# A graph network's head rebuilt: one product per node tile, earlier table split, five units selected ahead

## Chip, cores, metric

One core of one Trainium2 chip runs the whole kernel. The metric is device time in microseconds (us). An engine's share of the span, its queue and its waits are read from one profiled execution.

## The reference

Two graph layers over 3125 nodes with 64 channels and 100000 edges sorted by destination. Only layer 0 touches this change. It projects each node with weights of its type (two types), so that every node has four rows h1 to h4, and sums messages over edges:

```
h1..h4 = x @ W[node_type] + b[node_type]           # four projections, 3125 x 64 each
w5e    = edge_feat @ W5[edge_type] + b5[edge_type]
num    = sum(h3[dst] * (h4[src] + w5e), -1)
score  = softmax(num[:, None] / 4, axis=-1)[:, 0]
out    = h1 + segment_sum(score[:, None] * (h2[src] + w5e), dst)
x      = layernorm(x + out)                         # then layer 1, and a second layernorm
```

## The kernel before

**Names.** Nodes are cut into NT = 25 tiles of NP = 125. Edges are cut into CHUNKS = 98 chunks `c` of 2 x 512, one half of the edge list per 64 channels. `H` holds the four projections in SBUF (h1, h2 and h4 interleaved, h3). `d_h24` is the copy of h2 and h4 in DRAM from which rows are fetched by source node.

**The head** does the following, each engine in its program's order.

- DVE and ACT count, for every node, the rows of the destination list that end before it (L1053 on DVE for the first 8 tiles, L659 on ACT for 17). DVE turns the counts into row numbers `row_i` (L1074). POOL then looks up 25 rows (L585), and DVE finds in them where each node's edges end (L1120).
- DVE builds `x_typed`, the features masked by node type, in two parts: the first FIRST = 750 nodes, then the rest (L1067). PE makes h2 and h4 tile by tile from them in a first pass (L826), ACT copies each bank to `H` (L664). In a second pass PE makes h3 and h1 (L833), with the nodes in another order, ACT copies again (L667).
- SP stores h2 and h4 to `d_h24` once the first pass is through (L434). POOL's gathers (L599) wait for that store.
- When all of `H` is there, it is split into three bf16 parts `table0` whose sum is the f32 value: ACT rounds (L670), DVE subtracts (L1165), ACT rounds (L673), DVE subtracts (L1167). The two subtractions stand late in DVE's program, behind the computation of `first_i` and `last_i`.
- POOL gathers the rows of AHEAD = 6 chunks, then injects: 25 indirect stores (L619) that put each node's h3 at its first edge in `d_inj`, on top of zeros that SP wrote (28 stores of 896 KB, L418, L445, L450). SP waits for all injections (`s_inj`), stores one corrected row (L489), loads the first two chunks' `inj` (L469), then x (L493). Only then does SP's loop over the chunks c = 2, 3, ... begin.

**Gather or select.** A chunk needs 8 gathers of 128 rows from POOL (both halves, 4 tiles). For a chunk in PICKED the last of the 4 tiles is selected on PE instead, so POOL does 6. Two picked chunks make a unit `u`. For a unit, SP broadcasts its list of source nodes to all partitions (`slots_of_unit(u)`, SLOTS = 4 buffers; `load_pick(u)` for u of 4 and more). DVE compares the list with each of the 25 node tiles (one-hot, `one_hot0`, L1178), PE multiplies the three table parts by each one-hot (`pick0`, L872, 25 x 3 matmuls of 512 columns a unit), ACT copies the result (L707). The tiles of all units form one row that is cut into PIECES: the first PICK_LEAD = 3 units are two pieces each and are done ahead of the loop, the rest is cut into pieces of 6 or 7 tiles, one a step.

**The loop of layer 0.** For each step c, PE does: one piece of selection, `project0` and `add_rows` of chunk c + 1 (L881, L854, L859), its `inj` turned (L894), the numerator of chunk c (L909), the difference (L854), the probabilities of c - 1 (L918) and the sums of c - 2 (L927). It starts with c = -1. DVE's program has AHEAD_PIECES + 1 calls of `one_hot0` ahead of its loop, and its loop starts, also at c = -1, with the mask of chunk 0, which PE's `project0` of chunk 0 waits for. Within `one_hot0`, the first tile of a unit waits for that unit's list. POOL's gather of chunk c waits for the difference of chunk c - 8 (RING = 8 row buffers).

```
for p in range(AHEAD_PIECES + 1):        # DVE, ahead of its loop
    one_hot0(p)
...
if k == 0:                               # in one_hot0, first tile of unit u
    dve.wait_ge(slots_in[u % SLOTS], 16 * (u // SLOTS + 1))
...
for c in range(2, CHUNKS):               # SP, after s_inj, the fix row, two inj loads, x
    for u in range(SLOTS, UNITS):
        if c == max(2, first_piece(u) - AHEAD_PIECES - 3):
            load_pick(u)
```

Of the kernel before, what the change touches and what calls it, by code (L numbers as in the profile page):

```python
# [23 lines left out]
N_NODES = 3125  # L24
# [24 lines left out]
AHEAD = 6  # L49
# [3 lines left out]
FIRST = 6 * NP  # L53
# [15 lines left out]
PICK_LEAD = 3  # L69
PICK_RING = 6  # L70
PICKED = sorted([*range(0, CHUNKS, 2), 13, 25, 37, 49, 61, 73, 85])
# [8 lines left out]
def gnn_program(nc, t, out):  # L80
# [3 lines left out]
    with ctx:  # L84
# [306 lines left out]
        def _(sp):  # L391
# [39 lines left out]
            of_node = d_h24.rearrange("(i p) c -> p i c", i=NT)  # L431
            sp.wait_ge(s_sel, NT)
            for a, b in ((0, WHOLE), (WHOLE, NP)):
                sp.dma_start(of_node[a:b], H[a:b, :, C:3 * C]).then_inc(s_h24, 16)  # L434
# [11 lines left out]
            sp.wait_ge(s_slots, 48)  # L446
            for u in range(SLOTS):
                sp.dma_start(slots_of_unit(u), rows_of_unit(u)).then_inc(slots_in[u], 16)
# [31 lines left out]
            sp.wait_ge(s_injzero, 16 * ZEROS)  # L480
            sp.dma_start(idx[:, RING:CHUNKS, :], all_idx[:, RING:CHUNKS, :]).then_inc(s_idx[1], 16)

            def load_pick(u):
                sp.wait_ge(hot_ready[0], last_piece(u - SLOTS) + 1)
                sp.dma_start(slots_of_unit(u), rows_of_unit(u)).then_inc(slots_in[u % SLOTS], 16)

# [8 lines left out]
            for c in range(2, CHUNKS):  # L495
                s, r = c % 2, c // 2
                for u in range(SLOTS, UNITS):
# [70 lines left out]
        def _(pool):  # L568
# [4 lines left out]
            pool.iota(pick_i[:, :], pattern=[[NP, NT]], base=0, channel_multiplier=1).then_inc(s_iota, 1)  # L573
# [38 lines left out]
            pool.wait_ge(s_h24, 32)  # L612
# [39 lines left out]
        def _(act):  # L652
# [9 lines left out]
            for i in range(NT):  # L662
                act.wait_ge(s_proj, i + 1)
                act.activation(H[:, i, C:3 * C], bank[i % 4][0:NP, 0:2 * C], ACT.Copy).then_inc(s_sel, 1)  # L664
            for i in range(NT):
                act.wait_ge(s_proj, NT + i + 1)
                act.activation(H[:, i, :].rearrange("p (q c) -> p q c", q=4)[:, 0::3, :],  # L667
                               bank[(NT + i) % 4][0:NP, 0:2 * C].rearrange("p (q c) -> p q c", q=2), ACT.Copy).then_inc(s_sel, 1)
            act.wait_ge(s_sel, 2 * NT)
# [147 lines left out]
        def _(pe):  # L817

            pe.wait_ge(s_w24, 32)
            for i in range(NT):  # L820
# [651 lines left out]
```

## Time and profile before

| | |
|---|---|
| median of 3 timed runs | 1814.88 us (1814.51 to 1814.94) |
| the profiled execution's own time | 1812.94 us |
| its span | 1811.1 us |
| PE busy | 1628.9 us, 90% |
| DVE busy | 1626.9 us, 90% |
| POOL busy | 1317.6 us, 73% |
| ACT busy | 792.6 us, 44% |
| bytes moved | 322.18 MB, 178 GB/s in the mean |

The execution's time is the span plus what lies around it. Busy shares are means over stages: the head (to about 149 us), the loop of layer 0 (to about 958 us), and layer 1. In the timeline a row says when an instruction or a run of like ones began, how long it took, and in brackets how long its engine had idled before it and what ended that. Rows named SPq are DMAs that SP issues; their length is the time to issue, not to land.

### The profile page before, as it was taken

To read this page: it belongs to the slowest core of one execution; us is meant where nothing else is said; L and a number is where in the kernel's file an instruction comes from. 1 tells how busy PE (TensorE), PEld (TensorE's weight loads), DVE (VectorE), ACT (ScalarE), POOL (GpSimd) and SP (SyncE) were. 2 spreads that over 40 slices of the span, in tenths; PEclk is the share of its full clock that TensorE was granted. 3 is DMA by queue.
4 is the path that set the end of the run, shared out by engine and by line. 5 is a ranking of instruction groups with operands and counts; after the bars stand their busy time and mean duration, and the time that the engine had idled before them with its cause. 6 is when DMAs were issued, how large, how long until landed. Compare 5 with 4: busy or idle time off the path is not lost.

```text
span 1811.1 us, 28657 instructions
## 1 busy us (share of the span) xinstructions
PE 1628.9 (90%) x8720; PEld 1031.5 (57%) x8720; DVE 1626.9 (90%) x3313; ACT 792.6 (44%) x1508; POOL 1317.6 (73%) x1377
## 2 busy tenths in 40 slices
PE   6599999999999999999860799999999999999946
PEld 6545666666666666666550455555555555555535
DVE  6645999999999999999977599999999999999975
ACT  4202333333333333333331366666666666666641
POOL 6777777777777777777755677777777777777744
PEclk9799999999999999999975899999999999999965
DMA  9975666666666666666652266555566655555541
GB/s 313 378 200 150 175 180 174 181 174 180 176 178 175 179 176 178 177 176 179 183 144 67 69 185 187 187 185 186 185 186 183 188 184 184 184 184 184 179 136 49
DMA packets 216628, 322.18 MB, mean 178 GB/s; under 512 B 62017, under 2 KB 124026, under 8 KB 216347
## 3 DMA queue, kind: packets, MB, share of 16 engines
q1 hardware_dynamic: 128556, 147.55, 27.6%
q0 software_dynamic: 44016, 70.01, 16.8%
q10 hardware_dynamic: 43904, 102.79, 15.0%
q8 instruction: 71, 1.16, 0.3%
q14 instruction: 81, 0.66, 0.1%
HBM read 186.93 MB, written 133.22 MB: 177 GB/s over the span
## 4 chain that ended last, share of the span: by engine, by line
PE 41%; POOL 40%; issue 13%; DVE 2%; DMA 2%; ACT 1%; SPq 0%; ACTq 0%; DVEq 0%; POOLq 0%
POOL rows L609 31%; PE wide L872 21%; PE wide L881 4%; POOL block L599 4%; PE wide L854 4%; PE bank L927 2%; PE bank L909 2%; PE bank L894 2%; PE bank L918 2%; POOL block L585 2%; POOL rows L599 1%; POOL typed L629 1%; POOL d_inj L619 1%; PE wide L859 1%; PE wide L1019 1%
## 5 line engine op out<-in xcount | busy, mean ns | idle before, releaser
L609 POOL DMA_INDIRECT rows<-d_x,idx x588 | 557.2, 948 | 186.3 <-issue 178.9
L599 POOL DMA_INDIRECT block<-d_h,idx x496 | 480.7, 969 | 151.2 <-issue 150.6
L970 PE MATMUL wide<-late,ntype_i 125*128 125x512 bf16 x975 | 220.9, 382 | 49.7 <-DVE ntype_i L1318 49.7
L872 PE MATMUL wide<-late,typed 125*128 125x512 bf16 x728 | 220.1, 384 | 19.1 <-DVE late L1178 18.9
L970 PE MATMUL wide<-edge_lists,ntype_i 125*128 125x512 bf16 x936 | 209.9, 379 | 0.0
L599 POOL DMA_INDIRECT rows<-d_h,idx x176 | 168.4, 957 | 53.6 <-issue 53.3
L872 PE MATMUL wide<-edge_lists,typed 125*128 125x512 bf16 x672 | 199.9, 379 | 0.0
L970 PEld LDWEIGHTS wide<-late,ntype_i 125*128 125x128 bf16 x975 | 96.2, 99 | 156.2 <-DVE ntype_i L1318 50.1
L981 PE MATMUL wide<-ident,block 128*128 128x128 f32 x784 | 142.1, 307 | 38.6 <-DVE block L1358 28.1
L1205 DVE TENSOR_TENSOR_SCAN h3d<-keep,h3d,bank 128x512 f32<-128x512 bf16 x98 | 124.9, 1275 | 31.8 <-PE bank L894 20.4
L696 ACT ACTIVATE q_sb<-wide 128x512 f32<-128x512 f32 x98 | 58.4, 596 | 216.2 <-PE wide L859 135.4
L970 PEld LDWEIGHTS wide<-edge_lists,ntype_i 125*128 125x128 bf16 x936 | 91.8, 98 | 100.2
L776 ACT ACTIVATE bank<-prob_wide 128x512 f32<-128x512 f32 x98 | 59.0, 602 | 205.2 <-DVE block L1358 202.5
L981 PEld LDWEIGHTS wide<-ident,block 128*128 128x128 f32 x784 | 110.6, 209 | 62.4 <-DVE block L1358 45.5
L872 PE MATMUL wide<-late,ntype_i 125*128 125x512 bf16 x364 | 139.5, 383 | 0.0
L690 ACT ACTIVATE keep_late<-keep 128x512 bf16<-128x512 bf16 x98 | 61.7, 630 | 165.7 <-DVE run L1235 165.7
L1178 DVE TENSOR_SCALAR late<-msg,pick_of 125x512 bf16<-125x512 f16 x364 | 115.2, 381 | 16.8 <-PE wide L872 16.8
L1333 DVE TENSOR_TENSOR_SCAN h3d<-bank,h3d,keep 128x511 f32<-128x511 f32 x98 | 125.5, 1281 | 3.5
L1235 DVE TENSOR_TENSOR_SCAN run<-keep_late,run,bank 128x512 f32<-128x512 bf16 x98 | 125.5, 1280 | 3.5
L872 PEld LDWEIGHTS wide<-late,typed 125*128 125x128 bf16 x728 | 72.3, 100 | 97.0 <-issue 22.6
L872 PE MATMUL wide<-edge_lists,ntype_i 125*128 125x512 bf16 x336 | 127.3, 379 | 0.0
L1353 DVE TENSOR_TENSOR_SCAN block<-bank,block 128x512 f32<-128x512 f32 x98 | 124.3, 1268 | 1.4 <-ACT bank L776 1.4
(227 smaller groups left out, 3395.1 us busy)
## 6 DMA issues: line engine op xcount, KB each, us to landing
d_run<-block ACTq DMA_DIRECT2D x98, 512.0 KB
d_inj<-zeros SPq DMA_DIRECT2D x28, 896.0 KB, 15.6
inj<-d_inj SPq DMA_DIRECT2D x98, 256.0 KB
d_run<-stage ACTq DMA_DIRECT2D x98, 256.0 KB
feat<-in_ea16x3T SPq DMA_DIRECT2D x196, 96.0 KB
types<-d_type SPq DMA_DIRECT2D x196, 64.0 KB
keep<-d_keep SPq DMA_DIRECT2D x196, 64.0 KB
keep<-d_pen SPq DMA_DIRECT2D x196, 64.0 KB
```

The source lines that it names most:

```text
L599: pool.indirect_dma_start(out=ring[c % RING][:, j, h, :], out_offset=None, in_=d_h24, in_offset=bass.IndirectOffsetOnAxis(ap=idx[:, c, at: ...
L609: pool.indirect_dma_start(out=rows1[c % RING1][:, j, h, :], out_offset=None, in_=d_x1, in_offset=bass.IndirectOffsetOnAxis(ap=idx[:, c, at ...
L854: ins = pe.matmul(q_sum[s][:, j:CH:TILES], rows[j][:, which:4 * C:2], ident[:, :], is_transpose=True, start=False, stop=True, skip_group_c ...
L872: ins = pe.matmul(p_pick[s][:, 0:cols], table0[n][:, k, :], hot0[b][:, k - b * KT, 0:cols], start=(k == 0 and n == 0), stop=(k == NT - 1 a ...
L881: pe.matmul(q_sum[s], w5[:, :], featm[s][:, :], start=True, stop=True)
L970: ins = pe.matmul(p_hot[s], table[q][:, SPLIT * k:SPLIT * (k + 1), :].rearrange("p b c -> p (b c)"), hot[s][:, k, :], start=(k == 0 and q ...
L981: ins = pe.matmul(p_out1[:, q * CH + j * P:q * CH + (j + 1) * P], src[:, j:CH:TILES], ident[:, :], is_transpose=True, start=True, stop=True)
L1178: ins = dve.tensor_scalar(hot0[b][:, k - b * KT, 0:cols], pick_slots[u % SLOTS][0:NP, 0:cols], pick_of[:, k:k + 1], None, ALU.is_equal)
L1205: dve.tensor_tensor_scan(h3d[s][:, :], keep[s][:, :], p_inj[:, :], h3d[1 - s][:, CH - 1:CH], ALU.mult, ALU.add).then_inc(h3_ready[s], 1)
L1235: dve.tensor_tensor_scan(run[s][:, :], keep_late[s][:, :], p_prob[:, :], run[1 - s][:, CH - 1:CH], ALU.mult, ALU.add).then_inc(run_ready[s ...
L1333: dve.tensor_tensor_scan(before[s][:, 1:CH], p_m[c % 3][:, 0:CH - 1], keep[s][:, 1:CH], before[s][:, 0:1], ALU.max, ALU.add).then_inc(befo ...
L1353: dve.tensor_tensor_scan(run_s[s][:, :], p_decay[:, :], expm[s][:, :], run_s[1 - s][:, CH - 1:CH], ALU.mult, ALU.add).then_inc(s_run[s], 1)
```

## The change

PICKED gets six more odd chunks (79, 87, 89, 91, 93, 95), 62 entries in 31 units instead of 56 in 28; PICK_LEAD goes from 3 to 5, AHEAD from 6 to 8. The typed features are stored tile by tile in the order that the second pass used (node = p * 25 + i), so one product of 256 columns per tile gives all four projections, and the second pass goes. The store to `d_h24` is cut into three parts. The lists of units 0 to 3 are loaded ahead of the weights and most zeros, and `load_pick` is also called for unit 4 ahead of the wait for the zeros. `row_i` is made available in three parts. The table split's subtractions move ahead in DVE's program.

```diff
-AHEAD = 6
+AHEAD = 8
-FIRST = 6 * NP
+FIRST = 6
-PICK_LEAD = 3
+PICK_LEAD = 5
-PICKED = sorted([*range(0, CHUNKS, 2), 13, 25, 37, 49, 61, 73, 85])
+PICKED = sorted([*range(0, CHUNKS, 2), 13, 25, 37, 49, 61, 73, 79, 85, 87, 89, 91, 93, 95])
@@ SP @@
-            of_node = d_h24.rearrange("(i p) c -> p i c", i=NT)
-            sp.wait_ge(s_sel, NT)
-            for a, b in ((0, WHOLE), (WHOLE, NP)):
-                sp.dma_start(of_node[a:b], H[a:b, :, C:3 * C]).then_inc(s_h24, 16)
+            of_node = d_h24.rearrange("(p i) c -> p i c", i=NT)
+            for i, k in ((0, 10), (10, 19), (19, NT)):
+                sp.wait_ge(s_sel, k)
+                for a, b in ((0, WHOLE), (WHOLE, NP)):
+                    sp.dma_start(of_node[a:b, i:k, :], H[a:b, i:k, C:3 * C]).then_inc(s_h24, 16)
+            sp.wait_ge(s_slots, 48)
+            for u in range(SLOTS):
+                sp.dma_start(slots_of_unit(u), rows_of_unit(u)).then_inc(slots_in[u], 16)
...
-            sp.wait_ge(s_slots, 48)
-            for u in range(SLOTS):
-                sp.dma_start(slots_of_unit(u), rows_of_unit(u)).then_inc(slots_in[u], 16)
...
+            for u in range(SLOTS, PICK_LEAD):
+                load_pick(u)
             sp.wait_ge(s_injzero, 16 * ZEROS)
...
-                for u in range(SLOTS, UNITS):
+                for u in range(max(SLOTS, PICK_LEAD), UNITS):
                     if c == max(2, first_piece(u) - AHEAD_PIECES - 3):
                         load_pick(u)
@@ POOL @@
-            pool.iota(pick_i[:, :], pattern=[[NP, NT]], base=0, channel_multiplier=1).then_inc(s_iota, 1)
+            pool.iota(pick_i[:, :], pattern=[[1, NT]], base=0, channel_multiplier=NT).then_inc(s_iota, 1)
...
-            pool.wait_ge(s_row_i, 1)
             for i in range(NT):
+                if i in (0, 4, NT_DVE):
+                    pool.wait_ge(s_row_i, min(i, NT_DVE) // 4 + 1)
...
-            pool.wait_ge(s_h24, 32)
+            pool.wait_ge(s_h24, 16 * 6)
@@ ACT @@
-                act.activation(H[:, i, C:3 * C], bank[i % 4][0:NP, 0:2 * C], ACT.Copy).then_inc(s_sel, 1)
-            for i in range(NT):
...
+                act.activation(H[:, i, :], bank[i % 4][0:NP, 0:4 * C], ACT.Copy).then_inc(s_sel, 1)
@@ PE @@
+            pe.wait_ge(s_w31, 64)
             for i in range(NT):
...
-                    ins = pe.matmul(bank[i % 4][0:NP, 0:2 * C], x_typed[k][:, i * NP:(i + 1) * NP], w_nodes[:, k, C:3 * C],
+                    ins = pe.matmul(bank[i % 4][0:NP, 0:4 * C], x_typed[k][:, i * NP:(i + 1) * NP], w_nodes[:, k, :],
...
-            for i in range(NT):
-                pe.wait_ge(s_sel, NT + i - 3)
-                for k in range(2):
-                    ins = pe.matmul(bank[(NT + i) % 4][0:NP, 0:2 * C], x_typed[k][:, i:N_NODES:NT],
...
@@ DVE @@
+            then(dve.memset(row_i[:, :], 0))
...
                 if i % 4 == 3:
                     then(ins)
-            then(dve.memset(row_i[:, :], 0))
+                    dve.tensor_copy(row_i[0:NP, i - 3:i + 1], full_rows[:, i - 3:i + 1]).then_inc(s_row_i, 1)
...
-                    dve.scalar_tensor_tensor(x_typed[k][:, a:b], ntype_i[:, a:b], float(k), xT[:, a:b], ALU.is_equal, ALU.mult).then_inc(s_typed, 1)
+                    to = x_typed[k][:, a * NP:b * NP].rearrange("c (i p) -> c i p", p=NP)
+                    of_type, of_x = (src.rearrange("c (p i) -> c i p", i=NT)[:, a:b, :] for src in (ntype_i, xT))
+                    dve.scalar_tensor_tensor(to, of_type, float(k), of_x, ALU.is_equal, ALU.mult).then_inc(s_typed, 1)
...
-            dve.tensor_copy(row_i[0:NP, :], full_rows[:, :]).then_inc(s_row_i, 1)
-            typed_features(FIRST, N_NODES)
+            dve.tensor_copy(row_i[0:NP, NT_DVE:NT], full_rows[:, NT_DVE:NT]).then_inc(s_row_i, 1)
+            typed_features(FIRST, NT)
...
             for i in range(NT):
+                if i == BOUNDS[3]:
+                    dve.wait_ge(s_rounded, 1)
+                    dve.tensor_tensor(by_table(left0), H_by_table, by_table(table0[0]), ALU.subtract).then_inc(s_left, 1)
...
             dve.wait_ge(s_mbcol, 1)
+            dve.wait_ge(s_rounded, 2)
+            dve.tensor_tensor(table0[2], left0, table0[1], ALU.subtract).then_inc(s_left, 1)
...
-            dve.wait_ge(s_rounded, 1)
-            dve.tensor_tensor(by_table(left0), H_by_table, by_table(table0[0]), ALU.subtract).then_inc(s_left, 1)
-            dve.wait_ge(s_rounded, 2)
-            dve.tensor_tensor(table0[2], left0, table0[1], ALU.subtract).then_inc(s_left, 1)
```

## Rows read from the trace of the kernel before

**Rows 1.** Table of stretches: us, busy PE PEld DVE ACT POOL, PEclk, DMA, GB/s.
```profile
149.00:153.00 4.00, 4.00 (x12) 1.46 (x11) 3.57 (x7) 0.00 (x0) 3.08 (x4) 0.50 0.84 218
300.00:850.00 550.00, 550.00 (x3202) 360.57 (x3200) 529.36 (x1197) 196.15 (x408) 417.41 (x436) 1.00 0.63 177
```

**Rows 2.** Timeline, POOL: start, length (us), line, operation, target<-source [idle before].
```profile
16.89 3.23 POOL L585 DMA_INDIRECT block<-in_dst,row_i  x1 [11.35 <-DVE row_i L1074]
52.25 0.94 POOL L599 DMA_INDIRECT rows<-d_h,idx  x1 [0.30 <-issue]
73.47 4.06 POOL L599 DMA_INDIRECT block<-d_h,idx  x1 [0.31 <-issue]
80.33 3.63 POOL L599 DMA_INDIRECT block<-d_h,idx  x1 [0.30 <-issue]
110.48 1.00 POOL L619 DMA_INDIRECT d_inj<-H,first_i  x1 [0.31 <-issue]
141.17 0.97 POOL L619 DMA_INDIRECT d_inj<-H,first_i  x1 [0.30 <-issue]
936.93 0.94 POOL L599 DMA_INDIRECT rows<-d_h,idx  x1 [0.30 <-issue]
```

**Rows 3.** The timeline, PE, layer 0.
```profile
87.23 1.01 PE L872 MATMUL wide<-late,typed 125*128 125x512 bf16 x2 [18.90 <-DVE late L1178]
890.11 1.12 PE L881 MATMUL wide<-featm,w 128*128 128x512 f32 x2 [0.94 <-DVE featm L1196]
896.14 1.12 PE L881 MATMUL wide<-featm,w 128*128 128x512 f32 x2 [0.72 <-DVE featm L1196]
922.32 1.13 PE L854 MATMUL wide<-ident,block 128*128 128x128 f32 x4 [4.35 <-DMA block<-d_h,idx]
927.73 1.29 PE L881 MATMUL wide<-featm,w 128*128 128x512 f32 x2
```

**Rows 4.** Chain that ended last, by time: start, length (us), what.
```profile
145.03 3.10 DMA inj<-d_inj
149.29 6.65 PE wide L872 x21
191.08 4.54 PE wide L872 x21
199.36 4.53 PE wide L872 x21
```

**Rows 5.** Groups by form, PE: xcount | busy us, mean ns | idle before.
```profile
L826 PE MATMUL bank<-w_nodes,typed 65*125 65x128 f32 x100 | 22.0, 420 | 16.3 <-DVE typed L1067 16.3
```

**Rows 6.** The timeline, PE, the kernel's last stage.
```profile
1776.79 0.62 PE L1019 MATMUL wide<-typed,ident 125*125 125x64 f32 x2
1777.21 0.62 PE L1020 MATMUL wide<-wm,feat 65*125 65x64 f32 x2
```

**Rows 7.** Groups by form, DVE, the first 66 us.
```profile
L1067 DVE SCALAR_TENSOR_TENSOR typed<-ntype_i,late 65x750 f32<-65x750 int32 x2 | 1.8, 933 | 0.0
L1067 DVE SCALAR_TENSOR_TENSOR typed<-ntype_i,late 65x2375 f32<-65x2375 int32 x2 | 5.2, 2622 | 0.0
L1108 DVE SCALAR_TENSOR_TENSOR stage<-stage,q_sb 98x128 f32<-98x128 f32 x2 | 0.8, 416 | 0.1
L1111 DVE SCALAR_TENSOR_TENSOR msg<-stage,stage 98x256 f16<-98x256 f32 x1 | 0.4, 426 | 0.0
```

**Rows 8.** Timeline, SP's queue; the length is the time to issue.
```profile
38.65 5.31 SPq L434 DMA_DIRECT2D d_h<-H  x2
143.38 0.23 SPq L489 DMA_DIRECT2D d_inj<-fix  x1
146.27 0.37 SPq L485 DMA_DIRECT2D msg<-d_pick  x1
```

**Rows 9.** The timeline, DVE, around the loop's start.
```profile
151.98 2.10 DVE L1178 TENSOR_SCALAR edge_lists<-msg,pick_of 125x512 bf16<-125x512 f16 x7
161.46 0.75 DVE L1196 SCALAR_TENSOR_TENSOR featm<-types,type_of_row,feat 128x512 f32<-128x512 bf16 x1 [1.66 <-DMA feat<-in_ea16x3T]
```

More of the change, by code:

```diff
@@ L478, in _ @@
                 load_keep(c, 0, halves(c))
-            sp.wait_ge(s_injzero, 16 * ZEROS)
-            sp.dma_start(idx[:, RING:CHUNKS, :], all_idx[:, RING:CHUNKS, :]).then_inc(s_idx[1], 16)
             def load_pick(u):
@@ L485, in load_pick @@
                 sp.dma_start(slots_of_unit(u), rows_of_unit(u)).then_inc(slots_in[u % SLOTS], 16)
+            for u in range(SLOTS, PICK_LEAD):
+                load_pick(u)
+            sp.wait_ge(s_injzero, 16 * ZEROS)
+            sp.dma_start(idx[:, RING:CHUNKS, :], all_idx[:, RING:CHUNKS, :]).then_inc(s_idx[1], 16)
             sp.wait_ge(s_fix_row, 1)
@@ L663, in _ @@
                 act.wait_ge(s_proj, i + 1)
-                act.activation(H[:, i, C:3 * C], bank[i % 4][0:NP, 0:2 * C], ACT.Copy).then_inc(s_sel, 1)
-            for i in range(NT):
[L666 to L669, printed above, removed]
+                act.activation(H[:, i, :], bank[i % 4][0:NP, 0:4 * C], ACT.Copy).then_inc(s_sel, 1)
+            act.wait_ge(s_sel, NT)
             act.activation(by_table(table0[0]), H_by_table, ACT.Copy).then_inc(s_rounded, 1)
@@ L819, in _ @@
             pe.wait_ge(s_w24, 32)
+            pe.wait_ge(s_w31, 64)
             for i in range(NT):
-                if i * NP in (0, FIRST):
+                if i in (0, FIRST):
                     pe.wait_ge(s_typed, 4 if i else 2)
@@ L825, in _ @@
                 for k in range(2):
-                    ins = pe.matmul(bank[i % 4][0:NP, 0:2 * C], x_typed[k][:, i * NP:(i + 1) * NP], w_nodes[:, k, C:3 * C],
+                    ins = pe.matmul(bank[i % 4][0:NP, 0:4 * C], x_typed[k][:, i * NP:(i + 1) * NP], w_nodes[:, k, :],
                                     start=(k == 0), stop=(k == 1))
                 ins.then_inc(s_proj, 1)
-            pe.wait_ge(s_w31, 64)
-            for i in range(NT):
-                pe.wait_ge(s_sel, NT + i - 3)
-                for k in range(2):
-                    ins = pe.matmul(bank[(NT + i) % 4][0:NP, 0:2 * C], x_typed[k][:, i:N_NODES:NT],
-                                    w_nodes[:, k, :].rearrange("p (q c) -> p q c", q=4)[:, 0::3, :], start=(k == 0), stop=(k == 1))
-                ins.then_inc(s_proj, 1)
-            pe.wait_ge(s_sel, 2 * NT)
+            pe.wait_ge(s_sel, NT)
             pe.wait_ge(s_const, 16 * 5)
@@ L1300, in _ @@
                     one_hot(u, half)
-            dve.wait_ge(s_sel, 2 * NT)
+            dve.wait_ge(s_sel, NT)
             dve.wait_ge(s_fixed, 32)
```

## Prediction

> **What bounds the kernel now.** I read the profile from the busy shares inward: which engine never rests, where that ends, and what holds the first step back. In the table of stretches the long middle of layer 0 shows PE busy for 550.00 of 550 us at full granted clock [rows 1]. POOL has no gap either: row lookups from 16.89, the first gather at 52.25, the injections from 110.48, the last gather at 936.93 [rows 2]. Both engines are full, so the question is which of them ends the layer. The PE timeline answers it: from the loop's start to the last selection piece (c = 89) it works without a pause; after it PE waits 0.94 us for DVE at 890.11 and 4.35 us for gathered rows at 922.32, and the step c = 95 begins at 927.73 [rows 3]. So POOL ends the layer, but only just: without its waits, the five steps c = 90 to 94 at the 6.03 us of the steps at 890.11 and 896.14, where DVE sets the pace, would have put c = 95 at 890.1 + 5 x 6.03 = 920.3. POOL's lateness is worth some 7 us, not more. What follows c = 95 (the drain, layer 1) is not touched by the change. My measure is therefore the start of step c = 95.
>
> One step of the loop is 8.28 us: 4.53 of it 21 selection matmuls (7 tiles of 3, 0.647 a tile), 3.75 the rest [rows 4]. The loop began at 149.29, and its first piece took 6.65 instead of 4.53 [rows 4]: PE had stood still, and from 149 to 153 us it was granted half its clock, 1.2 GHz [rows 1].
>
> **The change part by part.**
>
> *More selection.* 31 units instead of 28 are 775 tiles instead of 700: 75 x 0.647 = 48.5 us more on PE. 12 gathers leave POOL, 12 x 1.248 = 15.0 us (1.248 is 110.48 - 52.25 = 58.23 less two stalls of 3.12 and 2.69, over 42 gathers [rows 2]). Of the tiles, 125 instead of 75 stand ahead of the loop and 650 instead of 625 in it, over 95 pieces instead of 91; one piece stands at c = -1 in both. From the loop's start to the end of c = 93: 643 x 0.647 + 94 x 3.75 = 416.1 + 352.5 = 768.6. The last piece has one tile, so c = 93 runs at DVE's 6.03 rather than PE's 4.4: +1.7; then a wait for DVE as at 890.11, +0.9; then c = 94, 6.0. Step c = 95 thus begins 777.2 after the loop's start; before it was 927.73 - 149.29 = 778.4. **From the loop's start on, the change gains 1.2 us**: what POOL no longer costs, the extra tiles take. All else is decided by when the loop starts.
>
> *One product per tile.* 25 tiles took 22.0 us of PE [rows 5], 0.86 a tile, four instructions of 0.21. Now 256 columns stream against a weight block instead of 128. At the end of the kernel, matmuls of 125 weight columns and only 64 streamed columns start 0.42 per two, 1776.79 to 1777.21 [rows 6]: the same 0.21. So something other than the columns sets the pace there, and I take 0.86 a tile; the upper bound is 1.71, if the pace doubles with the columns. The second pass of 25 tiles goes; all of H is there after one.
>
> *Features read with a stride.* The two products that build the typed features now read both inputs 100 bytes apart. No row shows that. The nearest: a two-input operation that reads one input 32 bytes apart takes 0.416 for 128 elements, where a contiguous one takes 0.426 for 256 [rows 7]. With the fixed part of 0.15 (from 0.933 for 750 and 2.622 for 2375 elements, 1.04 ns each [rows 7]) that is 2.05 ns each, double. So the first pair takes 3.4 instead of 1.9, the second 10.0 instead of 5.2: 6.3 us more on DVE, if the doubling holds; nothing, if not. I take the doubling. PE then starts at 17.7, has its first six tiles by 22.9, waits to 27.7 for the second pair, and ends 19 tiles later near 46 (some 2 us of that for the low clock after a pause, as in the loop's first piece [rows 1, 4]). SP, whose list stores wait for DVE operations queued behind those products, reaches the table stores 3 to 6 us later than the 38.65 of before [rows 8].
>
> *Table in DRAM (G).* Lookups start near 7 instead of 16.89, so POOL is through them at 43 to 48 instead of 52.25. It then waits for the last of the six stores, issued near 46.6, plus some 3.4 (the injected rows need 3.10 from issue to landing [rows 4]): G = 50, bounds 43 (free strides, lookups alone) and 55.
>
> *Eight chunks ahead and the injections.* 56 gathers instead of 42 now stand before the injections: 69.9 us. The table split's two DVE subtractions, moved earlier, still fall into this stretch; before they stretched one gather each to 4.06 and 3.63 [rows 2]. S = 5.8, at best 0. Injections take 24 x 1.279 = 30.7 and SP's fix store follows 2.2 after the last one starts (141.17 to 143.38 [rows 2, 8]). t = 50 + 69.9 + 5.8 + 30.7 + 2.2 = 158.6, against 143.38. Off this path: PE's 125 tiles start near 73 instead of 87.23 [rows 3] and end by 157, hidden before t.
>
> *A wait that is not written as one.* DVE builds eleven pieces of one-hots before its loop, PE selects the eleventh at c = -1. The eleventh piece is now the first of unit 5. SP preloads the lists of units 0 to 3 and, by the new loop, of unit 4. Unit 5's list is still issued at c = 2, behind the wait for all injections, the fix store, two injection loads and the load of x. Before, the piece in that place belonged to unit 3, whose list was there. On the queue of before that issue slot is 146.27, 2.9 after the fix store at 143.38 [rows 8]. Queued behind DVE's wait: the mask of chunk 0, thus PE's first projection, thus the loop. The landing has no row. Low bound: 3.1 after issue like the injection load [rows 4], L = 6.0 after t. High: the features issued just behind landed at 161.46 [rows 9], L = 18.1. I take 10, nearer the injection load, with the load of all of x just ahead. Then 7 one-hots 2.1 [rows 9], a piece on a PE that stood still 6.65 [rows 4], half the fixed step 1.9, 0.2 of signalling. The loop starts at 158.6 + 10 + 10.9 = 179.5; it started at 149.29, of which 2.1 was the slow first piece, which now lies ahead of the loop and is counted there.
>
> The Trainium skill (DMA: Bandwidth & Descriptors, Queues, rings and completion order) says that each DMA engine takes the descriptors of a queue's ring in their order. By it the list cannot pass the x load where they share an engine, which agrees with the late landing at 161.46; the sum keeps the bounds above.
>
> *Sum.* 179.5 - 149.29 = +30.2, less 1.2: **+29.0**. The profiled execution took 1812.94 (span 1811.1 and 1.84 around it): 1842. The median of the three timed runs stands 1.9 above that execution; the sum stays on the execution's own time.
>
> **The rivals.**
>
> *Free strides.* If DVE reads 100 bytes apart at 1.04 ns, H is whole at 38.3, G = 47.5, S = 2.7: t = 153.0, +23.4, so 1836; with L = 6 and G = 45, 1830. For it: nothing but the lack of a row. Against it: the doubling at 32 bytes [rows 7].
>
> *The list costs nothing.* If unit 5's list landed before PE ends its 125 tiles, the loop would start with the injections, 5.9 after t: 164.5, +14.0, 1827, and with free strides 1821. Against it: the order in the SP program.
>
> *POOL is the bound, and the end comes sooner.* POOL never pauses [rows 2], and the change takes 15.0 us of gathers from it and starts it 2 to 7 earlier; if that set the end, 1791 to 1796. Its place is the step c = 95, its price 17 to 22 us; it decides only if PE's loop starts before 133, so that PE is through before POOL. With 56 gathers and the injections ahead of it, that would need G near 24.
>
> *Columns are paid for.* If a tile costs 0.86 x 2 = 1.71, H is whole at 60, G = 64, +43, 1856. The Trainium skill (TensorE: Matmul & The Clock Gate, Back-to-back issue gap) has the gap between matmuls grow with the streamed columns, which by itself gives the 1.71; 64 and 128 columns at one pace [rows 5, 6] speak against it here.
>
> *Nothing changes.* If the head gains just what the tiles cost (loop start at 150), 1813; needs G near 42 and no list wait.
>
> **How the numbers follow.** Forecast 1842 (L from 6 to 14: 1838 to 1846; L = 18: 1850): 0.54. Free strides 0.22. List free 0.09. Columns 0.06. POOL the bound 0.05. Nothing changes 0.04. The range 1826 to 1852 leaves out the last three and half of the free list, about 0.19. A measurement of this kernel tells 0.2% (3.6 us) from no change: faster 0.05, same 0.04, slower 0.91.
>
> **What would show it.** Right: a single typed-feature pair of 10 us; PE pausing inside the projection; tiles still 0.86 apart; DVE idle before the first one-hot of unit 5 until a DMA lands some 10 us after SP's fix store; PE idle until then; the loop starting near 180 and running 8.28 a step; POOL pausing before chunk 8 and no PE waits for rows near the end. Wrong: a loop start before 160, or PE waiting for rows at the end.

## The result and the profile after

The changed kernel takes 1859.75 us (median of 8 runs, 1858.72 to 1862.06), the kernel before 1813.68 beside it: a ratio of 1.0255, 95% interval 1.0244 to 1.0266. The forecast was 1842 within 1826 to 1852. The direction was right, the size was not. The profiled execution took 1861.41 (span 1859.6), 48.5 us more than the one before the change.

First the head, as a chain from engine to engine. Timelines of the changed kernel, one fence for each engine (start, length in us, line, operation, target<-source, idle before and what ended it): DVE's feature pairs, PE's product, ACT's last copy of it, SP's table stores and POOL's first row lookup and first gather.

```profile
14.17 3.00 DVE L1064 SCALAR_TENSOR_TENSOR typed<-ntype_i,late 65x750 f32<-65x750 int32 x2
17.52 9.02 DVE L1064 SCALAR_TENSOR_TENSOR typed<-ntype_i,late 65x2375 f32<-65x2375 int32 x2
```

```profile
17.31 43.00 PE L827 MATMUL bank<-w_nodes,typed 65*125 65x256 f32 x100 [17.31 <-DVE typed L1064]
```

```profile
60.35 0.38 ACT L668 ACTIVATE H<-bank 125x256 f32<-125x256 f32 x1 [1.32 <-PE bank L827]
```

```profile
39.75 21.85 SPq L435 DMA_DIRECT2D d_h<-H  x6
```

```profile
7.13 1.11 POOL L589 DMA_INDIRECT block<-in_dst,row_i  x1 [1.58 <-DVE row_i L1052]
64.22 3.92 POOL L603 DMA_INDIRECT rows<-d_h,idx  x1 [16.15 <-DMA d_h<-H]
139.50 1.00 POOL L623 DMA_INDIRECT d_inj<-H,first_i  x1 [0.30 <-issue]
```

The product has 100 instructions of 0.43 us, 1.71 a tile, where [rows 5] had 0.86 for half the columns. PE never pauses in it: the second feature pair ends at 26.54, 1.0 us before the slow product asks for it with its seventh tile. SP's six stores stretch over 21.85 us because each waits for tiles, and POOL, through with its lookups at 48, stands 16.15 us until the table is in DRAM. In [rows 2] the first gather came at 52.25; here at 64.22.

Then the way from the fix store to the loop, as the chain that ended last gives it (start, length, what):

```profile
172.38 1.06 DMA d_inj<-fix
...
174.33 0.33 SPq L496
174.70 9.53 DMA msg<-d_pick
184.26 1.94 DVE late L1176 x7
186.24 6.03 PE wide L866 x21
...
194.14 4.53 PE wide L866 x21
```

The fix store (143.38 in [rows 8]) goes out at 172.38. Behind it SP issues two injection loads, x and only then the list of unit 5, which lands 9.53 us after its issue; DVE has stood 27.05 us for it. The loop starts at 194.14 instead of 149.29 [rows 4]: +44.85 of the 48.5.

The rest, PE's timeline at the end of layer 0 (the projections that begin a step):

```profile
960.14 1.12 PE L875 MATMUL wide<-featm,w 128*128 128x512 f32 x2 [0.18 <-DVE featm L1194]
966.16 1.13 PE L875 MATMUL wide<-featm,w 128*128 128x512 f32 x2 [0.71 <-DVE featm L1194]
974.21 2.07 PE L875 MATMUL wide<-featm,w 128*128 128x512 f32 x2 [2.74 <-DVE featm L1194]
```

The last is step c = 95, 780.07 after the loop's start against 778.4 before. The waits for gathered rows of [rows 3] are gone, a wait of 2.74 for DVE stands in their place (DVE had itself waited 1.58 for a load of edge features). Step c = 95 comes 46.5 later than before, and the other 2.0 come behind it.

### The profile page after: what moved, and what is told of

It reads as the page before. It is cut to its first block, busy times and chain, and to the rows that moved or that the text cites. A ratio compares the mean times of both kernels' runs of the same rounds, so it can differ in the third digit from the quotient of the medians.

```text
span 1859.6 us, 29004 instructions
## 1 busy us (share of the span) xinstructions
PE 1651.7 (89%) x8857; PEld 1022.5 (55%) x8857; DVE 1657.0 (89%) x3390; ACT 792.8 (43%) x1495; POOL 1315.8 (71%) x1365
## 4 chain that ended last, share of the span: by engine, by line
PE 46%; POOL 36%; issue 12%; DMA 3%; DVE 2%; ACT 1%; SPq 0%; ACTq 0%; DVEq 0%; POOLq 0%
POOL rows L613 30%; PE wide L866 23%; PE wide L875 4%; PE wide L848 4%; PE bank L921 2%; PE bank L903 2%; PE bank L827 2%; PE bank L912 2%; PE bank L888 2%; POOL block L603 2%; PE wide L853 1%; POOL typed L633 1%; POOL d_inj L623 1%; POOL rows L603 1%; PE wide L1013 1%
## 5 line engine op out<-in xcount | busy, mean ns | idle before, releaser
L603 POOL DMA_INDIRECT block<-d_h,idx x486 | 468.2, 963 | 148.2 <-issue 147.9
L866 PE MATMUL wide<-late,typed 125*128 125x512 bf16 x806 | 242.0, 382 | 26.2 <-DVE late L1176 26.2
L964 PE MATMUL wide<-late,ntype_i 125*128 125x512 bf16 x975 | 220.7, 382 | 49.8 <-DVE ntype_i L1316 49.8
L603 POOL DMA_INDIRECT rows<-d_h,idx x174 | 172.2, 990 | 99.7 <-issue 52.5
L866 PE MATMUL wide<-edge_lists,typed 125*128 125x512 bf16 x744 | 221.3, 379 | 0.0
L964 PE MATMUL wide<-edge_lists,ntype_i 125*128 125x512 bf16 x936 | 209.9, 379 | 0.0
L1176 DVE TENSOR_SCALAR late<-msg,pick_of 125x512 bf16<-125x512 f16 x403 | 127.8, 382 | 48.1 <-DMA msg<-d_pick 27.0
L866 PE MATMUL wide<-late,ntype_i 125*128 125x512 bf16 x403 | 153.7, 381 | 0.0
L866 PEld LDWEIGHTS wide<-late,typed 125*128 125x128 bf16 x806 | 79.6, 99 | 112.1 <-DVE late L1176 17.2
L866 PE MATMUL wide<-edge_lists,ntype_i 125*128 125x512 bf16 x372 | 140.9, 379 | 0.0
L1176 DVE TENSOR_SCALAR edge_lists<-msg,pick_of 125x512 bf16<-125x512 f16 x372 | 117.9, 381 | 14.4 <-PE wide L866 14.3
L975 PE MATMUL wide<-ident,block 128*128 128x128 f32 x784 | 115.4, 291 | 10.4 <-DVE block L1351 5.3
```

The lines of the kernel that those rows point to most:

```text
L603: pool.indirect_dma_start(out=ring[c % RING][:, j, h, :], out_offset=None, in_=d_h24, in_offset=bass.IndirectOffsetOnAxis(ap=idx[:, c, at: ...
L866: ins = pe.matmul(p_pick[s][:, 0:cols], table0[n][:, k, :], hot0[b][:, k - b * KT, 0:cols], start=(k == 0 and n == 0), stop=(k == NT - 1 a ...
L964: ins = pe.matmul(p_hot[s], table[q][:, SPLIT * k:SPLIT * (k + 1), :].rearrange("p b c -> p (b c)"), hot[s][:, k, :], start=(k == 0 and q ...
L975: ins = pe.matmul(p_out1[:, q * CH + j * P:q * CH + (j + 1) * P], src[:, j:CH:TILES], ident[:, :], is_transpose=True, start=True, stop=True)
L1176: ins = dve.tensor_scalar(hot0[b][:, k - b * KT, 0:cols], pick_slots[u % SLOTS][0:NP, 0:cols], pick_of[:, k:k + 1], None, ALU.is_equal)
```

## Experiments

Differences are taken against 1859.75 for the changed kernel and the median of the kernel before in the same runs (1813.2 to 1815.2).

### 1. The list of unit 5 loaded early

```diff
-            for u in range(SLOTS, PICK_LEAD):
+            for u in range(SLOTS, PICK_LEAD + 1):
                 load_pick(u)
-                for u in range(max(SLOTS, PICK_LEAD), UNITS):
+                for u in range(max(SLOTS, PICK_LEAD + 1), UNITS):
```

> The list of unit 5 is issued together with that of unit 4, ahead of SP's wait for the injections; nothing else is changed. My theory (the list wait is on the path): DVE no longer idles 27.05 us before the first one-hot of unit 5, the loop starts some 5.9 us after the fix store at 172.4 (as before the change), so near 178 instead of 194.1, and the time falls by about 16 us to 1844. Rival (the list only hides another wait that ends as late): the loop still starts near 194 and the time stays within 2 us of 1860.

1842.23 us, ratio 1.0161 (1.0144 to 1.0178): 17.5 less. DVE's row in that place, timeline:

```profile
163.41 2.15 DVE L1176 TENSOR_SCALAR late<-msg,pick_of 125x512 bf16<-125x512 f16 x7 [4.77 <-PE wide L866]
```

It waits for PE's buffer now, not for a DMA, and starts 21 us sooner. PE's timeline where it turns the injected rows, the last thing ahead of the loop's start as counted here:

```profile
177.54 0.66 PE L888 MATMUL bank<-ident,inj 128*128 128x128 f32 x4 [0.51 <-DMA inj<-d_inj]
```

So the loop starts at 178, as expected, and step c = 95 begins at 957.16, 17.05 sooner. The list wait was on the path. The wait of 0.51 says how close the next bound lies: PE, with its 125 tiles, comes to this point only half a microsecond ahead of the injections.

### 2. Two passes of 128 columns again

```diff
-  pe.matmul(bank[i % 4][0:NP, 0:4 * C], x_typed[k][:, i * NP:(i + 1) * NP], w_nodes[:, k, :], ...)
+  pe.matmul(bank[i % 4][0:NP, 0:2 * C], x_typed[k][:, i * NP:(i + 1) * NP], w_nodes[:, k, C:3 * C], ...)
...
+  # a second loop over the tiles for columns 0:C and 3C:4C, as before the change
```

> The product of 256 columns is cut in two passes of 128 columns again, the table's columns first; the strided features, the early lookups, the split stores and all else stay as in the changed kernel. Theory 'columns' (an instruction costs by its streamed columns: 0.21 us for 128, 0.43 for 256) and theory 'block' (below) both give tiles 0.86 us apart in the first pass, held up by the second feature pair (ends at 26.5), the table's columns whole at 43, the first gather near 48 instead of 64.2, and the loop and the end about 16 us sooner: 1844. Rival (something else delays the table, such as the stride of the stores or the lookups): the first gather stays past 55 and the time falls by less than 8 us.

1850.01 us, ratio 1.0198 (1.0181 to 1.0215): 9.7 less, not 16. PE's timeline, then POOL's:

```profile
17.70 5.46 PE L831 MATMUL bank<-w_nodes,typed 65*125 65x128 f32 x24 [17.70 <-DVE typed L1074]
26.94 16.57 PE L831 MATMUL bank<-w_nodes,typed 65*125 65x128 f32 x76 [3.78 <-DVE typed L1074]
```

```profile
50.82 0.94 POOL L603 DMA_INDIRECT rows<-d_h,idx  x1 [2.43 <-DMA d_h<-H]
75.29 0.94 POOL L603 DMA_INDIRECT block<-d_h,idx  x1 [7.31 <-DVE end L1134]
```

With 0.86 a tile PE does wait for the second pair (3.78 us) and the first gather starts at 50.82: the forecast had 50. But 14 gathers later POOL stands 7.31 us. Chunk 2 goes to a buffer that held the looked-up rows, and DVE reads the last of these behind the table split's first subtraction, which the change moved ahead of them and which here waits 21.45 us for both passes. That is a second hidden wait of the change; in the changed kernel it is covered, since its gathers are later. From the first gather to the first injection it is 79.2 us here and 75.3 in the changed kernel, so the wait costs 3.9 net of the other stalls of both; with a first gather 2.8 later than this run's expectation it makes up the 6 us that are missing.

### 3. What a product costs

Three runs ask why a tile took 1.71. The first widens the stationary block:

```diff
+                cols = NP if i in (FIRST - 1, NT - 1) else P
-                    ... x_typed[k][:, i * NP:(i + 1) * NP], w_nodes[:, k, :],
+                    ... x_typed[k][:, i * NP:i * NP + cols], w_nodes[:, k, :],
```

> One product of 256 columns as in the changed kernel, but the stationary block has 128 columns (the tile's 125 and the first 3 of the next, whose results nobody reads) in 23 of the 25 tiles. Theory 'columns': nothing changes, 1.71 us a tile, 1860. Theory 'block' (the projection in the loop streams 512 f32 columns against a block of 128 in the same 0.43 us an instruction that 256 columns take here against 125, so the narrow block is what doubles the price): 0.86 a tile, H whole near 45 instead of 60.7, the first gather near 48.5 and the time some 15 us lower, 1845.

1858.48 us, ratio 1.0247 (1.0230 to 1.0264), a tile still 1.7: the block is not it. The second puts products by themselves ahead of the head's:

```diff
+            for block, width in ((NP, 512), (NP, 256), (NP, 192), (NP, 128), (NP, 64), (NP, 32), (P, 512), ...):
+                for n in range(15):
+                    pe.matmul(bank[n % 4][0:block, 0:width], x_typed[n % 2][:, n % 5 * NP:n % 5 * NP + block], both[:, 0:width], ...)
```

> Ahead of the product PE runs 16 groups of 15 f32 products whose results nobody reads, with stationary blocks of 125, 128, 96 and 64 columns and 32 to 512 streamed columns; so the head starts later by their time, and the time itself tells nothing. What is read is the time of one product by block and width at full granted clock. Theory 'columns': 8 cycles for each streamed column with every block (0.43 us a product of 128 columns, 0.85 of 256, 1.71 of 512), with no floor at 64. Theory 'block': a block of 128 columns takes half of that. A floor set by the weight load, as I had read it from two rows before the change, would show as one price for 32, 64 and 128 columns.

Groups by form (rows*block, rows x streamed columns, instructions | busy us, mean ns; two instructions make a product, and the busy time over the count is the pace):

```profile
L826 PE MATMUL bank<-w_nodes,typed 65*128 65x512 f32 x30 | 25.9, 1066 | 0.0
L826 PE MATMUL bank<-w_nodes,typed 65*128 65x256 f32 x30 | 13.0, 634 | 0.0
L826 PE MATMUL bank<-w_nodes,typed 65*125 65x256 f32 x30 | 13.0, 631 | 0.0
L826 PE MATMUL bank<-w_nodes,typed 65*125 65x192 f32 x30 | 9.8, 524 | 0.0
L826 PE MATMUL bank<-w_nodes,typed 65*125 65x128 f32 x30 | 6.6, 417 | 0.0
L826 PE MATMUL bank<-w_nodes,typed 65*125 65x64 f32 x30 | 6.4, 412 | 0.0
L826 PE MATMUL bank<-w_nodes,typed 65*125 65x32 f32 x30 | 6.5, 395 | 0.0
```

An instruction takes 0.22 for 32, 64 and 128 columns, then 0.33 for 192, 0.43 for 256, 0.86 for 512. So the flat price that I had read from [rows 5, 6] is there, but it ends at 128 columns, just where the kernel before stood. Both theories missed: there is a floor, and the block does nothing. The loop's projection stayed unexplained, 512 columns in 0.43 an instruction (the 0.86 of x2 in the chain above). The third run varies the rows and repeats the block:

```diff
+            for rows, width, still in ((P, 512, 0), (P, 256, 0), (P, 128, 0), (96, 512, 0), (65, 512, 0), (64, 512, 0), (32, 512, 0), ...):
+                for n in range(15):
+                    pe.matmul(bank[n % 4][:, 0:width], other[0 if still else n % 4][0:rows, :], zeros[0:rows, 0:width], ...)
```

> Ahead of the product PE runs groups of 15 f32 products whose results nobody reads, all with blocks of 128 columns: 128, 96, 65, 64 and 32 rows with 512 streamed columns; 128 and 65 rows with 512, 256 and 128, once with a new block for each product and once with the same one. The time itself tells nothing; the time of one product does. Open: the loop's projection takes 0.86 us for 512 columns and 128 rows, where the probe before gave 1.73 for 512 columns and 65 rows. If the rows set it, 128 rows take 0.86 and 65 take 1.73; if a repeated block does, the groups with the same block take 0.86 whatever the rows; if neither, all take 1.73 and the difference lies elsewhere.

```profile
L828 PE MATMUL bank<-zeros 65*128 65x512 f32 x60 | 26.1, 593 | 0.0
L828 PE MATMUL bank<-zeros 32*128 32x512 f32 x30 | 24.5, 1008 | 0.0
L840 PE MATMUL bank<-w_nodes,typed 65*125 65x256 f32 x100 | 21.7, 379 | 0.0
L828 PE MATMUL bank<-zeros 128*128 128x256 f32 x60 | 13.3, 379 | 0.0
L828 PE MATMUL bank<-zeros 128*128 128x128 f32 x60 | 7.0, 275 | 0.0
```

The third of these rows is the surprise: it is the head's own product, unchanged, and it took 21.7 us instead of 43.0, because of what PE had done before. New or repeated block made no difference, nor did 128 or 65 rows: 0.43 us for 512 columns. The table of stretches (us from and to, length, PE busy and instructions, granted clock, DMA share, GB/s) shows the first 128-row products get faster as they run, the clock fall from 1.00 (2.4 GHz) to 0.50 (1.2 GHz) soon after the group with 32 rows begins at 87.06, and 1.00 again in the group of 128 rows that follows from 111.48:

```profile
23.60:27.00 3.40, 3.39 (x4) 1.00 1.02 424
27.00:30.40 3.40, 3.40 (x9) 1.00 1.01 416
86.00:88.00 2.00, 2.00 (x5) 1.00 0.00 0
90.00:92.00 2.00, 2.00 (x4) 0.50 0.00 0
116.00:120.00 4.00, 4.00 (x11) 1.00 0.00 0
```

So the suspicion is the clock: 1.2 GHz in the head's product of the changed kernel, whose stretch has 1.00 in the clock column. In the first of these rows an instruction takes about twice what it takes in the second, both under 1.00; I read a 1.00 ahead of the first change on record as no reading.

### 4. Products on zeros ahead, with a pause left

```diff
+            pe.wait_ge(s_zeros, 1)
+            for n in range(14):
+                pe.matmul(bank[n % 4][:, :], zeros[:, 8 * P:9 * P], zeros[:, 0:CH], start=True, stop=True)
             pe.wait_ge(s_w24, 32)
```

The same lines were added to the changed kernel, to the kernel before, and to the changed kernel with the early list.

> The changed kernel with 14 f32 products of 128 rows and 512 columns on zeros ahead of the head's product, in time in which PE had nothing to do; their results are not read. The probe before showed one and the same instruction (65x256 f32) at 0.43 us after an idle PE and at 0.217 after such products. Theory 'half clock' (the head's product ran at 1.2 GHz, though the clock column of the stretch says 1.00): the tile takes 0.87 us instead of 1.71, the second feature pair (ends at 26.5) holds PE, H is whole near 43, the first gather starts near 50 and the time falls by 14 us to 1846. Theory 'columns' (256 columns cost 1.71 a tile whatever PE did before): nothing changes, 1860.

> The kernel before with the same 14 products ahead. Half-clock theory: both passes run at half their time (0.47 us a tile instead of 0.88 and 0.94), PE is through with them near 40 instead of 62; but the row lookups still end at 52.25 and the loop still starts near 149, so the time stays within 2 us of 1813. Rival (PE's passes are on the path of the kernel before): the time falls by more than 5 us.

> The changed kernel with both: the products ahead and unit 5's list loaded early. If the two causes stand side by side, the gains add up, 17.5 and 14: 1828, with the loop starting near 164. Rival (with both gone, PE's 125 tiles ahead of the loop become the bound): they start near 73 and take 81, so they would end near 155 and not bind; if they bind, the time stays over 1833.

1860.32 us (1.0254, 1.0239 to 1.0269), 1814.70 (1.0001, 0.9992 to 1.0010) and 1842.23 (1.0155, 1.0140 to 1.0170): the products changed none of the times. Stretches and PE's timeline of the first:

```profile
19.00:22.00 3.00, 3.00 (x10) 0.57 1.11 281
22.00:40.00 18.00, 17.62 (x42) 0.50 1.02 415
```

```profile
17.73 8.92 PE L830 MATMUL bank<-w_nodes,typed 65*125 65x256 f32 x24 [1.19 <-DVE typed L1067]
```

PE paused 1.19 us for the features, began the product at the higher level, and fell to 0.50 near 19.4 (0.57 in the mean from 19 to 22), while the product ran. From there a tile takes 1.71 under a clock of 0.50, on record this time: the pace of the changed kernel. In the third run the pause was 0.63 us and the first six tiles took 5.42 us, the higher pace; then PE stood 3.98 us for the second feature pair, and the other 19 tiles took 1.73 each. In the kernel before PE paused 1.13 us within its first pass, and then ran like this:

```profile
25.00:30.00 5.00, 5.00 (x25) 0.50 1.02 419
```

These are 25 instructions of 128 columns in 5 us, under 0.50 on record. It is the pace of [rows 5], which thus ran at the lower level. What the higher level would give to the changed kernel, none of the three shows.

### 5. Without a pause

17 products instead of 14, and the features in three pairs, so that PE need not wait for them. The two go together: the third run above shows what a wait for the second pair does.

```diff
+SECOND = 15
-            typed_features(FIRST, NT)
+            typed_features(FIRST, SECOND)
+            typed_features(SECOND, NT)
```

> The changed kernel with 17 products on zeros ahead (not 14) and the features built in three pairs of 6, 9 and 10 tiles, so that PE has no pause before or inside the head's product. With 14 products there was a pause of 1.19 us, the granted clock fell to 0.50 at the start of the product, and the tile stayed at 1.71. Theory 'half clock': without the pause PE stays at 2.4 GHz, a tile takes 0.87, H is whole near 41, the first gather starts with the end of the lookups near 52 instead of 64.2, the fix store near 160, and the time falls by 12 us to 1848. Rival (the clock falls in this product anyway, or the tile costs 1.71 at either level): 1860.

> The run before with unit 5's list loaded early too. If the slow product and the list wait are the two misses of the sum and stand side by side, the time falls by 12 and 17.5 to 1830, the loop starting near 166: what is left over the 1813 of before is the 14 gathers more ahead of the injections (17.5). Rival (another wait takes over): over 1838.

1846.40 us (1.0174, 1.0159 to 1.0190), 13.4 less than the changed kernel; with the early list 1829.23 (1.0084, 1.0068 to 1.0099), 30.5 less: the two causes add up (17.5 + 13.4 = 30.9). The first run's PE, stretch, POOL and SP:

```profile
2.80 16.49 PE L822 MATMUL bank<-zeros 128*128 128x512 f32 x34 [2.80 <-DVE zeros L1044]
19.13 21.75 PE L831 MATMUL bank<-w_nodes,typed 65*125 65x256 f32 x100
```

```profile
19.00:40.00 21.00, 21.00 (x98) 1.00 1.02 389
```

```profile
52.65 0.94 POOL L604 DMA_INDIRECT rows<-d_h,idx  x1 [5.85 <-DMA d_h<-H]
```

```profile
158.63 0.24 SPq L493 DMA_DIRECT2D d_inj<-fix  x1
```

0.87 a tile, the first gather at 52.65, the fix store at 158.63; the forecast had 50 and 158.6. That the fix store agrees to a tenth is luck: the first gather is 2.7 late, and the gathers with their stalls take 73.2 instead of 75.7.

### 6. The parts alone

The kernel before with the early lookups alone (`row_i` in three parts, as in the change), the kernel before with the selection alone (62 entries, lead of five, eight chunks ahead, unit 4's list early), and the changed kernel with the selection set back:

```diff
-AHEAD = 8
+AHEAD = 6
-PICK_LEAD = 5
+PICK_LEAD = 3
-PICKED = sorted([*range(0, CHUNKS, 2), 13, 25, 37, 49, 61, 73, 79, 85, 87, 89, 91, 93, 95])
+PICKED = sorted([*range(0, CHUNKS, 2), 13, 25, 37, 49, 61, 73, 85])
```

> The kernel before with one part of the change alone: the row lookups begin after the first four rows are counted, not after all 25. My theory: lookups start near 7 instead of 16.9, are through by 44, and the first gather waits for the table's two stores (issued from 38.65) to near 47 instead of 52.25; the injections, the fix store and the loop start some 5 us sooner (near 144), POOL's late end goes with it, and the time falls by about 5 us, 1808. Rival (the early lookups meet DVE's feature products and stretch, or the head has another wait that ends as late): the loop still starts near 149 and the time stays within 2 us of 1813.

> The kernel before with the other part alone: 62 selected entries, five units and eight chunks ahead, unit 4's list loaded early and unit 5's not, as in the change; the head stays two passes with its lookups at 16.9. My theory, with the measured terms: first gather at 52.25, 56 gathers 69.9, stalls 5.8, injections 30.7 and 2.2, so the fix store at 160.9 instead of 143.4; list wait 11.9 as in the changed kernel and 9.9 from it to the loop: start near 183, +34, and 1.6 more in the loop: 1848. Rival (the gathers that POOL no longer makes pay for the larger lead): the time stays within 5 us of 1813.

> The changed kernel with its selection set back to 56 entries, three units and six chunks ahead, so that only the rebuilt head is left. My theory: the first gather stays at 64.2 (table whole at 60.7), 42 gathers 52.4, stalls 6.5, injections 30.7 and 2.2: fix store near 156 instead of 143.4, no list wait, the loop starts 5.9 later near 162 and the time rises by 12.6 us to 1826. If this and the selection alone add up, they should give the 46 us of the whole change: +12.6 and +35. Rival (the head costs nothing by itself, the lead of five units alone makes it late): within 3 us of 1813.

Lookups alone: 1815.96 (1.0009, 0.9997 to 1.0020), nothing. Selection alone: 1849.47 (1.0193, 1.0178 to 1.0209), +35. Head alone: 1829.36 (1.0086, 1.0070 to 1.0101), +15. The two halves make 50, the change 46. POOL's timeline of the head alone shows where the 4 overlap:

```profile
126.10 0.99 POOL L623 DMA_INDIRECT d_inj<-H,first_i  x1 [4.22 <-DMA d_inj<-zeros]
```

With six chunks ahead the injections wait 4.22 us for the zero fill. With eight, POOL is still gathering at that time, and in the changed kernel the injections follow the gathers without a wait (139.50, above). POOL's timeline with the early lookups alone:

```profile
51.18 0.94 POOL L600 DMA_INDIRECT rows<-d_h,idx  x1 [9.27 <-DMA d_h<-H]
112.06 0.99 POOL L620 DMA_INDIRECT d_inj<-H,first_i  x1 [3.21 <-DMA d_inj<-zeros]
```

POOL is through with the lookups 9 us before the table has landed, and then waits for the zero fill. The early lookups only let it wait elsewhere.

The rebuilt head alone, with the three feature pairs and the products ahead, 14 and then 17:

> Only the rebuilt head (56 entries, three units, six chunks ahead as before the change), with the products ahead of it and the features built in three pairs of 6, 9 and 10 tiles, so that PE need not wait. By my terms: H whole near 39, first gather near 46.5 instead of 52.25, 42 gathers 52.4, stalls 4, injections and fix store 33: fix store near 136, loop near 142 instead of 149.3, and 1807: the one candidate that would beat the kernel before. Rival (something else in the head ends as late, such as the zero fill that the injections wait for, or lookups slowed by the features): the loop starts at 148 or later and the time is no lower than 1812.

> The rebuilt head alone, as in the run with three pairs before it, whose executions fell into two groups (1816 to 1820 and 1829 to 1833), but with 17 products. Theory 'half clock': the two groups are the two clock levels in the head's product, decided by the pause of 0.62 us ahead of it; without the pause all executions lie at 1816, with the fix store near 144 as in the kernel before, whose lookups and zero fill end as late. Rival (the groups come from something else): both groups are seen again.

With 14, ahead of a pause of 0.62 us, the eleven executions fall into two groups: four at 1815.67 to 1820.34, seven at 1828.77 to 1833.12, and the second is where the head alone was without products. The profiled execution is of the first group, its product took 21.82 us. The granted clock, as a mean over each execution, parts the same groups: 0.940 to 0.943 in the first, 0.932 to 0.934 in the second. With 17 products all eleven lie at 1813.26 to 1817.62, ratio 1.0005 (0.9996 to 1.0014). So the +15 of the head is the clock in its product. At the higher clock it is as good as the old head and no better; POOL's and PE's timelines say why:

```profile
110.94 1.00 POOL L624 DMA_INDIRECT d_inj<-H,first_i  x1 [4.72 <-DMA d_inj<-zeros]
```

```profile
148.22 1.11 PE L892 MATMUL bank<-ident,inj 128*128 128x128 f32 x4 [19.35 <-DMA inj<-d_inj]
```

The injections wait for the zero fill to about where they began in [rows 2].

### 7. Two candidates

PE's 19 us ahead of that row are free, so more selection was put there: the last kernel, six chunks ahead, with five units ahead and 60 entries, and with four units and 58, the next unit's list early in both.

```diff
-PICK_LEAD = 3
+PICK_LEAD = 5
-PICKED = sorted([*range(0, CHUNKS, 2), 13, 25, 37, 49, 61, 73, 85])
+PICKED = sorted([*range(0, CHUNKS, 2), 13, 25, 37, 49, 61, 73, 79, 85, 89, 93, 95])
```

> A candidate that uses what the runs showed: the rebuilt head with PE kept busy ahead of it and three feature pairs, six chunks ahead (the gathers ahead of the injections cost the loop's start), but five units selected ahead with unit 5's list loaded early, and 60 entries. In the rebuilt head alone PE stood idle from 121 to 148; the 50 tiles more ahead of the loop fill that, PE ends them near 153 and the loop starts near 160 instead of 149. In it are 7 tiles fewer than before the change, POOL makes 4 gathers fewer (5 us). By PE step c = 95 comes near 920, by POOL near 923, instead of 927.7: some 4.5 us less, 1809. Rival (POOL's end was not what its gathers cost, or DVE's one-hots bind): no lower than 1814.

> The same with four units ahead (unit 4's list loaded early) and 58 entries: PE ends its 100 tiles near 137, the loop starts near 149 as before, with as many tiles in it as before and 2 gathers fewer on POOL. By POOL the end comes 2.5 us sooner, 1811. Rival as above: 1814.

1815.76 (1.0008, 0.9999 to 1.0017) and 1814.15 (0.9992, 0.9984 to 1.0001): no difference. PE's timeline of the first, its last steps:

```profile
912.88 1.13 PE L879 MATMUL wide<-featm,w 128*128 128x512 f32 x2 [0.77 <-DVE featm L1199]
...
931.52 1.12 PE L879 MATMUL wide<-featm,w 128*128 128x512 f32 x2 [0.72 <-DVE featm L1199]
```

PE waits for no gathered rows any more, it waits for DVE, some 6.03 us a step, as in [rows 3]; step c = 95 comes at 931.52 instead of 927.73. My 920 had charged these steps at PE's 4.4. In the second candidate PE still waits for gathered rows, 3.59 us at 921.60, and step c = 95 comes at 927.00.

The first candidate also tells what held the loop in the second run of experiment 5, the changed kernel without both causes. PE's timeline where it turns the injected rows, first of that run, then of the candidate:

```profile
161.76 0.66 PE L892 MATMUL bank<-ident,inj 128*128 128x128 f32 x4 [1.67 <-DMA inj<-d_inj]
```

```profile
161.49 0.60 PE L892 MATMUL bank<-ident,inj 128*128 128x128 f32 x4
```

With eight chunks ahead PE waits 1.67 us for the injections. With six they land long before, PE waits for nothing, and it is no sooner there, since its own 125 tiles take until then. What the two runs differ by, 13.5 us in the medians and 11.6 in the profiled executions, lies in the loop, which has one unit less: 770 us to step c = 95 instead of 780.

## Why the prediction was right and wrong

**The step that failed** is "so something other than the columns sets the pace there, and I take 0.86 a tile". It rested on two rows with one price for 64 and 128 columns [rows 5, 6] and took it to hold at 256. Experiment 3 shows the price flat up to 128 columns and rising in proportion beyond, at the lower clock. [rows 6] lie in a stretch of the kernel before with this granted clock:

```profile
1775.00:1780.00 5.00, 4.75 (x24) 0.50 0.23 56
```

I had not set the clock beside them, nor asked at which level [rows 5] ran; by experiment 4 it was the lower one too. The rival "Columns are paid for" had the right price and its 1856 was nearest, with a chance of 0.06. It has a condition that I had not named: 1.71 is the price at 1.2 GHz. At 2.4 GHz the same tile takes 0.87, the forecast's price (experiment 5), and the changed kernel 13.4 us less. The Trainium skill (TensorE: Matmul & The Clock Gate, Back-to-back issue gap) gives N / 1.2 ns for a single matmul of N streamed columns when cold and N / 2.4 + 2.5 when warm. The traces agree beyond 128 columns, with a factor of two for one of these f32 instructions: 256 columns took 433 and 217 ns, 512 took 863 and 435.

**Term by term.** Strides: 3.0 and 9.0 us for the feature pairs, 3.4 and 10.0 forecast; the doubling was nearly right. That PE would wait for them was right at 0.86 a tile (3.78 us, experiment 2) and void at 1.71. First gather: 64.22 for 50, +14.2, of which experiment 2 gives back 13.4 with a tile of 0.86. Gathers and stalls to the first injection: 75.3 for 75.7. Injections and fix store: 32.9 for 32.9. List: 11.9 for 10, of which 9.53 is the landing that had no row; then 9.9 for 10.9. Loop to c = 95: 780.1 for 777.2, mostly the wait of 2.74 for DVE, which the sum had at 0.9. After c = 95: 2.0 for nothing. PE waits there for gathered rows 48 us in all, in the kernel before 3.4, but these waits do not set the length: from step c = 95 to the end it is 885.4 us here and 883.4 before, 882.9 in experiment 1 with 50 us of such waits and 883.5 in experiment 2 with 4. The 2.0 is no more than such executions differ by. Sum: 1842 + 14.2 - 0.4 + 1.9 - 1.0 + 2.9 + 2.0 = 1861.6, the profiled execution's 1861.4.

**What was right.** The wait that is not written as one: 17.5 us (experiment 1). POOL's pause ahead of chunk 8 was there, 31.13 us. The larger lead delays the loop: with both other causes gone 15 us remain (experiment 5). The sum put that on the 14 gathers more ahead of the injections, 17.5 us, and had PE's 125 tiles hidden, from 73 to 157. They are hidden in the changed kernel too, though they begin at 86.94 and end 3 us before the fix store; but without the other causes they bind nearly as late as the gathers, and with six chunks ahead they hold the loop alone (experiment 7). That the loop itself would gain next to nothing was right, 1.2 us forecast as a gain and 1.6 lost: the waits for rows went, the extra tiles came, and DVE sets the pace of the last steps.

**What the sum overlooked without harm:** the buffer of chunk 2 waits for DVE's last row lookups, and the earlier table split delays these. With a tile of 0.86 at the lower clock, in two passes, this cost some 4 us (experiment 2).

## What to carry to other kernels

Set the granted clock beside every row from which a price is taken, and doubt a clock column ahead of its first change. A price that is flat over two sizes is a floor and says nothing beyond the larger one; ask where it ends. When a lead is raised by one, walk each queue for the item that is now needed one step sooner: here one list behind an unrelated wait cost 17.5 us, more than the slow product's 13.4.

## What the runs showed of the hardware

- By their pace, the f32 products of 65 rows on the head's data ran at 1.2 GHz throughout, in 192.57 us of unbroken work (experiment 3, second run). After products of 128 rows the same product ran 21.7 us at the higher level, and after a pause of 1.19 us it fell back within its first tiles (experiment 4). As a group of 32-row products followed others at 1.00, the clock fell to 0.50 between 88 and 90 us, and was at 1.00 again at 116, within the 128-row products behind it (experiment 3, third run). Rows and data differ between these runs; which of them counts was not separated.
- Floor of an f32 instruction at the lower level: 0.22 us, whether 32, 64 or 128 columns stream. At the higher level 128 columns took 0.117 (7.0 us for 60).
- Two inputs read 100 bytes apart: 4.5 us an operation for 2375 elements, where contiguous ones took 2.62 [rows 7].
